# Zero-padded rows and columns for three small matmuls of a Mamba and FFN layer

## What was changed

`spread_b` multiplies over all 128 rows of `b_split` instead of rows 64 to 127; rows 0 to 63 are set to zero once. `dt_proj` multiplies over all 128 rows of `x_dbl`, with zeros in rows 64 to 127 of `w_dt_sb`. `x_proj` makes 128 output rows instead of 96, with zeros in the weight columns 96 to 127, and ScalarE copies all of them to `x_dbl`. Three memsets on VectorE, at the start, write the zeros.

```diff
-        w_x_sb = sb("w_x_sb", [P, HALVES, R + 2 * N])
-        w_dt_sb = sb("w_dt_sb", [R, D])
+        w_x_sb = sb("w_x_sb", [P, HALVES, P])
+        w_dt_sb = sb("w_dt_sb", [P, D])
...
             def x_proj(c):
...
-                    last = nc.tensor.matmul(to[0:R + 2 * N, :], w_x_sb[:, hf, :], xc[:, hf, :], start=(hf == 0),
-                                            stop=(hf == 1))
+                    last = nc.tensor.matmul(to[:], w_x_sb[:, hf, :], xc[:, hf, :], start=(hf == 0), stop=(hf == 1))
...
             def dt_proj(c, hf):
...
-                nc.tensor.matmul(to[:], w_dt_sb[:, hf * P:(hf + 1) * P], x_dbl[0:R, :], start=True,
+                nc.tensor.matmul(to[:], w_dt_sb[:, hf * P:(hf + 1) * P], x_dbl[:], start=True,
                                  stop=True).then_inc(dt_done, 1)
...
             def spread_b(s):
...
-                nc.tensor.matmul(b_bank[:], pick[R:P, n:n + 1].to_broadcast([P - R, P]), b_split[R:P, c % 2, :],
-                                 start=True, stop=True).then_inc(b_ready, 1)
+                nc.tensor.matmul(b_bank[:], pick[:, n:n + 1].to_broadcast([P, P]), b_split[:, c % 2, :], start=True,
+                                 stop=True).then_inc(b_ready, 1)
...
+            pe.wait_ge(padded, 1)
             x_proj(0)
...
-                nc.scalar.activation(x_dbl[0:R + 2 * N, :], src[0:R + 2 * N, :], ACT.Copy).then_inc(xdbl_ready, 1)
+                nc.scalar.activation(x_dbl[:], src[:], ACT.Copy).then_inc(xdbl_ready, 1)
...
             nc.vector.memset(zeros[:], 0.0).then_inc(dve_set, 1)
+
+            nc.vector.memset(w_x_sb[:, :, R + 2 * N:P], 0.0)
+            nc.vector.memset(w_dt_sb[R:P, :], 0.0)
+            nc.vector.memset(b_split[0:R].bitcast(F32), 0.0).then_inc(padded, 1)
             pre_stats(0)
```

More of the change, by code:

```diff
@@ L154, in build @@
         dve_set, act_set, pe_set, pool_set = sem("dve_set"), sem("act_set"), sem("pe_set"), sem("pool_set")
-        hi_done, lo_done = sem("hi_done"), sem("lo_done")
+        hi_done, lo_done, padded = sem("hi_done"), sem("lo_done"), sem("padded")
         ln_step = [sem("ln1_step"), sem("ln2_step")]
@@ L417, in _ @@
             sp.dma_start(conv_b, conv_rows.partition_broadcast(P)).then_inc(in_in, 16)
-            for dst, src in ((cols, cols_in), (w_x_sb, w_x), (w_dt_sb, w_dt), (a_neg, a_log)):
-                sp.dma_start(dst[:], src).then_inc(small_in, 16)
+            for dst, src in ((cols[:], cols_in), (w_x_sb[:, :, 0:R + 2 * N], w_x), (w_dt_sb[0:R, :], w_dt),
+                             (a_neg[:], a_log)):
+                sp.dma_start(dst, src).then_inc(small_in, 16)
             sp.dma_start(w_out_sb, w_out).then_inc(small_in, 16)
```

## The program it belongs to

```python
x_dbl = jnp.einsum('bld,ed->ble', xc, W_x)          # 256 -> 64 + 16 + 16
dt, B, C = (x_dbl[..., :r], x_dbl[..., r:r + n], x_dbl[..., r + n:])
delta = jax.nn.softplus(jnp.einsum('blr,dr->bld', dt, W_dt) + b_dt)
deltaA = jnp.exp(delta[..., None] * A)
deltaBu = (delta * u)[..., None] * B[:, :, None, :]
# for every l:  h = dA * h + dBu ;  y = sum over n of h * c
...
# FFN, for each of 8 experts
h = jax.nn.silu(x @ wg) * (x @ wu)
acc = acc + h @ wd
```

## Baseline

| | before |
|---|---|
| time, median of 3 | 894.29 us |
| profiled execution, its own time | 893.55 us |
| its span in the profile | 891.8 us |
| TensorE busy | 832.0 us (93%) |
| VectorE busy | 662.7 us (74%) |
| GpSimd busy | 658.6 us (74%) |
| ScalarE busy | 534.5 us (60%) |
| share of TensorE in the chain that ended last | 85% |
| spread of B (L256) | 128 matmuls, 504 ns mean, 64 rows x 128 columns |
| dt_proj (L242) | 32 matmul records, 633 ns mean, 64 rows x 128 columns |
| x_proj (L235) | 32 matmul records, 653 ns mean, 128 rows x 96 columns |

### Its profile

How to read it: one execution, slowest core, us unless ns; L and a number is a source line. 1 busy time by engine, 2 the same in 40 slices (tenths; PEclk the granted TensorE clock), 3 DMA queues, 4 the chain that set the end, 5 groups by cost and what they waited for, 6 DMA issues and landing times.

```text
span 891.8 us, 9031 instructions
## 1 busy us (share of the span) xinstructions
PE 832.0 (93%) x2704; PEld 482.1 (54%) x2704; DVE 662.7 (74%) x819; ACT 534.5 (60%) x906; POOL 658.6 (74%) x344
## 2 busy tenths in 40 slices
PE   6387866999999999999999999999999999999998
PEld 3132323556556565556555565556556655666664
DVE  3476877887898878987887878887889889833332
ACT  2669547865686467755786558656776566333221
POOL 1598849998689968996889869996989988940000
PEclk9698986999999999999999999999999999999999
DMA  6163211111022112211112102211121112000000
GB/s 196 50 200 116 62 47 62 47 41 54 16 69 71 37 35 73 60 55 41 49 60 59 47 13 72 72 48 36 49 71 48 48 46 74 24 1 12 0 1 12
DMA packets 33937, 48.48 MB, mean 54 GB/s; under 512 B 3232, under 2 KB 15840, under 8 KB 33760
## 3 DMA queue, kind: packets, MB, share of 16 engines
q1 hardware_dynamic: 33888, 47.90, 17.6%
HBM read 45.53 MB, written 2.36 MB: 54 GB/s over the span
## 4 chain that ended last, share of the span: by engine, by line
PE 85%; POOL 5%; ACT 4%; DVE 3%; issue 2%; DMA 1%; SPq 0%; ACTq 0%; POOLq 0%; DVEq 0%
PE acc L303 24%; PE xb L284 15%; PE xb L286 13%; PE xb L285 13%; PE xb L226 6%; PE b_bank L256 5%; POOL hc L822 3%; PE xb L262 2%; PE xb L242 2%; ACT p_tile L553 2%; PE xb L247 1%; PE xb L271 1%; PE xb L235 1%; DVE ring L673 1%; POOL gu_lo L849 1%
## 5 line engine op out<-in xcount | busy, mean ns | idle before, releaser
L822 POOL TENSOR_TENSOR hc<-ring,c_tile 128x1024 f32<-128x1024 f32 x121 | 287.6, 2378 | 80.5 <-DVE ring L673 71.6
L284 PE MATMUL xb<-h_hi,gu_hi 128*128 128x512 f32 x512 | 297.6, 581 | 4.3 <-DVE h_lo L702 2.0
L553 ACT ACTIVATE p_tile<-xb 128x512 f32<-128x512 f32 x256 | 151.8, 598 | 249.8 <-PE xb L286 241.6
L679 DVE TENSOR_TENSOR p_tile<-xb,p_tile 128x512 f32<-128x512 f32 x256 | 175.3, 685 | 119.9 <-PE xb L286 102.8
L303 PE MATMUL acc<-p_tile,wd 128*128 128x512 f32 x512 | 259.7, 592 | 0.0
L830 POOL TENSOR_TENSOR y<-y,hc 128x1024 f32<-128x1024 f32 x105 | 250.4, 2385 | 1.0
L673 DVE TENSOR_TENSOR_SCAN ring<-ring,carry,dbu 128x512 f32<-128x512 f32 x192 | 243.4, 1271 | 0.2
L661 DVE TENSOR_TENSOR dbu<-b_bank,du 128x1024 f32<-128x1024 f32 x128 | 157.5, 1230 | 61.8 <-PE b_bank L256 38.4
L286 PE MATMUL xb<-h_hi,gu_lo 128*128 128x512 f32 x512 | 203.1, 397 | 0.0
L285 PE MATMUL xb<-h_lo,gu_hi 128*128 128x512 f32 x512 | 202.4, 395 | 0.0
L529 ACT ACTIVATE ring<-delta,a_neg 128x512 f32<-128x512 f32 x256 | 170.4, 715 | 15.7 <-POOL delta L841 9.4
(11 more groups left out here) (83 smaller groups left out, 508.6 us busy)
## 6 DMA issues: line engine op xcount, KB each, us to landing
c_tile<-c_rows SPq DMA_DIRECT2D x128, 256.0 KB, 3.2
p_tile<-in_w_gu SPq DMA_DIRECT2D x8, 512.0 KB, 5.2
tok<-in_x SPq DMA_DIRECT2D x8, 256.0 KB, 4.4
x<-in_x SPq DMA_DIRECT2D x8, 256.0 KB, 2.9
wd<-in_w_d SPq DMA_DIRECT2D x1, 2048.0 KB, 9.8
out_tokens<-x SPq DMA_DIRECT2D x8, 256.0 KB, 3.6
c_tile<-in_conv_rows SPq DMA_DIRECT2D x1, 512.0 KB, 6.8
hc<-in_w_mod SPq DMA_DIRECT2D x1, 384.0 KB, 5.7
```

The source lines that it names most:

```text
L284: nc.tensor.matmul(to[:], w_hi, h2_hi[:, c % 2, :], start=True, stop=False)
L553: nc.scalar.activation(p_tile[:, q % GROUP, :], bank_of["g", q][:], ACT.Silu).then_inc(silu_done, 1)
L679: nc.vector.tensor_tensor(p, bank_of["u", q][:], p, ALU.mult).then_inc(p_ready, 1)
L822: nc.gpsimd.tensor_tensor(to, ring[:, s % SLOTS], c_tile[:, s % C_SLOTS].unsqueeze(1).to_broadcast([P, HALVES, L]), ALU.mult).then_inc(mul ...
```

## A guess before measuring

TensorE was taken to bound the kernel from 180 us on. Spreads (42 us) and dt_proj (5) made 47, of which 37 were expected before GpSimd limits, plus perhaps 1 at start and end: 856 us, range 842 to 880.

## Timing with the edit

The edit saved 4.1% of the run time.

The kernel takes 856.54 us (median of 4 runs, 855.6 to 859.6) against 894.82 us for the kernel before in the same session: a ratio of 0.9585, 95% interval 0.9552 to 0.9618, 38.3 us less. The profiled execution spans 854.4 us (before: 891.8). TensorE's busy time went from 832.0 to 788.0 us; VectorE (660.8), GpSimd (658.8) and ScalarE (535.4) do the same work as before within 2 us, in less time.

What follows compares the result with a forecast made beforehand.

Steps and rivals of the forecast that it cites:

- The price of one spread: Around each spread of B on TensorE: 0.40 us beyond its streaming, as weights can't load under the neighbour between 128 and 64 rows.
- The number of spreads: About 104 of the 128 spreads fall where TensorE bounds, from 180 us; at 0.40 us each, 42 us can go.
- The strongest way to the other side: The 0.40 us comes from VectorE's product wait or the broadcast weight column, which stay: 896 us; chance of within 0.5%: 0.09.
- The dt_proj term: The 64-row dt_proj matmuls on TensorE: some 13 at the same estimated 0.40 us add 5 us of gain.
- Three quarters to four fifths of the gain: Of the 47 us only 37 come off, as GpSimd rises from 86.53 to about 93 of 100 us and becomes the limit.
- The start, perhaps 1 us: The first 180 us and the last 110 us, with hardly any spreads on TensorE's path, together gain perhaps 1 us.
- x_proj's columns and the memsets: Widening x_proj's 96 columns is worth nothing; the three memsets run during the first loads and cost at most 1 us.

## Review

### Why the prediction was right, and which of its steps were not

The main cause of the 38.3 us (894.82 to 856.54, ratio 0.9585): each spread of B was a 64-row matmul among 128-row ones, and going over to 64 rows and back cost 0.39 us of TensorE's time, 1.09 us for three steps where 0.70 is enough. TensorE paces the kernel from about 180 us on, so the loss lay on the path. With the spread alone widened the kernel took 858.63 us against 893.23; with all the rest of the change and the spread at 64 rows, 894.67.

- **The price of one spread, 0.40 us, and its reason.** Both held. The three steps around it (from the start of the matmul before it to the start of the second one behind it) fell from 0.32, 0.43 and 0.34 us to 0.23, 0.24 and 0.23. The weight loads of the spread and of the matmul behind it used to start with their own matmuls (500.65 and 501.08 us) and now start one matmul earlier (481.71 for the spread that starts at 481.94). On rows 0 to 63 the spread cost as much as on rows 64 to 127; on 112 rows it cost no more than on 128; and a second 64-row matmul right behind the first added only a plain step of 0.23 us. So it is the change of form that costs. The Trainium skill, "TensorEngine Tiling (Array Packing)", Key Properties, states that a change of tiling mode drains TensorE; the trace fits this with 0.39 us for there and back, though no run here shows the drain itself.
- **The number of spreads, 104 on TensorE's path.** The trace of the kernel before has 99 from 180 us on (the 30th of the 128 starts at 182.34 us), at 0.40 us each 2 us less.
- **The strongest way to the other side.** It was that the 0.40 us comes from the wait for VectorE ahead of each spread or from the broadcast weight column. Both are still there after the change, and the 0.39 us is gone: it falls.
- **The dt_proj term: at the same 0.40 us each, 5 us more.** This step failed. With dt_proj and x_proj widened and the spread left at 64 rows the kernel gained nothing (894.67 us against 893.23, ratio 1.001, 0.9998 to 1.0021). One of the two dt_proj of each chunk ran at the same time as the spread behind it, one in rows 0 to 63 and one in rows 64 to 127: both records start at 361.63 us. Widening it alone ended that and cost 0.23 us (2.34 to 2.57 for the stretch around the two), while the other dt_proj won 0.14: a chunk took 98.14 us instead of 98.07. Only together with the widened spread does it win anything. The stretch around the two then takes 2.18 us, where it takes 2.57 with the spread alone widened. Part of this is lost again: an FFN matmul later in the chunk has to wait for ScalarE, so that two steps of TensorE there take 1.34 us instead of 1.08. A chunk is 0.30 us shorter (92.50 to 92.20), and the kernel 2.1 us (858.63 to 856.54, with intervals that overlap). The estimate carried a price over from one matmul to another without reading the other's own rows. On this overlap the Trainium skill, "TensorE: Matmul & The Clock Gate", Part 3: Packing small matmuls, states that matmuls in different row groups of the array run concurrently, and the trace agrees for this pair.
- **Three quarters to four fifths of the gain, as GpSimd would become the limit.** The total of 37 us came out, but not in this way. GpSimd rose from 86.53 to 92.24 of 100 us, as forecast, and did not take over the pace: in the five middle chunks, from the 30th spread to the 110th, TensorE stayed busy 459.31 of 460.40 us. They took 490.0 us before, so a chunk became 5.92 us shorter (29.6 / 5), of the 6.24 that its 16 spreads had cost (16 x 0.39). More of the shortfall lies in the last 18 spreads, which gave 3.7 of 18 x 0.39 = 7.0 us: there TensorE's idle time grew from 2.3 of 99.1 to 4.8 of 95.4 us. TensorE's waits for other engines, before (180 to 780 us; us in total, times, longest):

```profile
PE xb L284 <- DVE h_lo L702: 1.3, 1, 1.3
PE xb L284 <- ACT p_tile L553: 0.8, 1, 0.8
PE xb L242 <- ACT p_tile L553: 0.3, 1, 0.3
```

After (180 to 750 us):

```profile
PE xb L283 <- ACT p_tile L554: 1.6, 2, 1.2
PE xb L283 <- DVE h_lo L703: 1.5, 1, 1.5
PE xb L270 <- POOL gate L840: 1.4, 1, 1.4
PE xb L241 <- ACT p_tile L554: 0.3, 1, 0.3
```

All but the last line of each are in the stretch of the last 18 spreads. GpSimd does hold TensorE up there, with its product of `gate` and `y` ahead of an output projection that did not wait before, but once and for 1.4 us; the waits for ScalarE grew by 0.8 us and that for VectorE by 0.2. So the limit that was named shows as one wait near the end, and not as a new pace.

- **The start, perhaps 1 us.** It gave 4.2 us: the first spread came 1.7 us earlier, and 2.5 us more came between it and the 30th. The first part can't be put down to the spread: with the memsets and a 64-row spread the first spread started at 25.8 us (on rows 0 to 63) and at 27.0 (on rows 64 to 127), before at 26.3, and with the 64-row spread issued twice and no memsets at 24.4.
- **x_proj's columns and the memsets.** The kernel with x_proj, dt_proj and all three memsets, but not the spread, is 1.4 us from the kernel before, with an interval that touches no change; the forecast of nothing and at most 1 us stands within that. The matmul records of x_proj start 0.43 us apart with 96 columns and with 128.

The time, 856.54 against a forecast of 856, is thus closer than its steps, and that close by luck: about 3 us too much for dt_proj (5 against 2.1), 2 too much for the number of spreads, 3 too little for the start, and a share of three quarters to four fifths that was right in sum for a reason that accounts for only 1.4 us of it. The main term, the price of a spread and where it comes from, was right by its mechanism.

### What to carry to other kernels

Read what a matmul costs from the starts of its neighbours, not from its own record: the record of the 64-row spread was 0.50 us beside 0.39, but the spread took 0.62 us of the queue (0.23 for its step and 0.39 for the change of form) instead of 0.23. In a stream of 128-row matmuls that TensorE paces, as here, a lone 64-row matmul is better padded with zero rows, or several of them put next to each other, so that they share one change of form. 112 rows were as good as 128; where between 64 and 112 the price sets in was not tried. The price differs with the place: of the two dt_proj of a chunk one cost 0.39 us at 64 rows and the other 0.14. Before widening a small matmul, look whether it runs side by side with another small one in the other half of the array; then widening takes something away.

### What the runs showed of the hardware that was not expected

A 64-row matmul in rows 0 to 63 and one in rows 64 to 127, next to each other in the queue and with separate banks, started at the same time (361.63 us for both, again 557.97 and 557.98, and seven times in all), although nothing in the kernel asks for it, and the time of the second one was not added: the stretch around them took 2.34 us, and 2.57 with either of them on 128 rows. And where a single spread of half the rows costs 0.39 us beyond its step, a second one right behind it adds a plain 0.23 us.
